# A decoder layer in float32: upper halves cast to float32r by ScalarE, and another order of loads and steps

## What was changed

1. `wtop` and `xtop` go, with their buffers. ScalarE writes `whi` straight from the loaded weights, and `xhi` straight from the bank that `xt3` filled, ahead of its copy to `xn3T`; the conversion to float32r makes the upper half. GpSimd subtracts `whi` and `xhi` themselves. The cast to `xhi` on GpSimd goes.
2. At the start the first part of con moves to SP's queue, w_qkv to the head of ScalarE's queue, and x tiles 4 to 7 ahead of the context.
3. The order of all engines but SP and the bank numbers are written anew.

```diff
     "ACT": """
-        xt.0.0 xt.1.0 xt.2.0 xt.3.0 cdft.0.0 vtr.0.0 cproj.0.0 vtr.0.1 whi.0.0 whi.0.1 vtr.1.0 vtr.1.1 cdft.1.0 cdft.2.0 exp.0.0
...
+        xt.0.0 xt.1.0 xt.2.0 cdft.0.0 vtr.0.0 cproj.0.0 whi.0.0 whi.0.1 whi.0.2 whi.0.3 vtr.0.1 cdft.1.0 vtr.1.0 vtr.1.1
...
             sp.dma_start(x_sb[:, 0:2, :], xv[:, 0:2, :]).then_inc(ld_x0, 16)
-            sp.dma_start(wqkv_sb[:], w_qkv).then_inc(ld_wqkv, 16)
+            sp.dma_start(con[:, 0:C_FWD], consts[:, 0:C_FWD]).then_inc(ld_id, 16)
             sp.dma_start(x_sb[:, 2:4, :], xv[:, 2:4, :]).then_inc(ld_x1, 16)
+            sp.dma_start(x_sb[:, 4:TILES, :], xv[:, 4:TILES, :]).then_inc(ld_x, 16)
             sp.dma_start(c_sb[:, 0:4, :], cv[:, 0:4, :]).then_inc(ld_c0, 16)
-            sp.dma_start(x_sb[:, 4:TILES, :], xv[:, 4:TILES, :]).then_inc(ld_x, 16)
             sp.dma_start(c_sb[:, 4:TILES, :], cv[:, 4:TILES, :]).then_inc(ld_c, 16)
...
-                    pool.wait_ge(wtop_ready, part + 1)
-                    nc.gpsimd.tensor_tensor(wlo[:, two], wup_sb[:, two], wtop[:, two].bitcast(F32), ALU.subtract).then_inc(wlo_ready, 1)
+                    pool.wait_ge(whi_ready, part + 1)
+                    nc.gpsimd.tensor_tensor(wlo[:, two], wup_sb[:, two], whi[:, two].bitcast(F32), ALU.subtract).then_inc(wlo_ready, 1)
                 if name == "xsp":
-                    pool.wait_ge(xtop_ready, a + 1)
+                    pool.wait_ge(xhi_ready, a + 1)
+                    pool.wait_ge(done["xt3"], a + 1)
...
-                    nc.gpsimd.tensor_copy(xhi[:, a % 2, :], xtop[:, a % 2, :].bitcast(F32)).then_inc(xhi_ready, 1)
-                    nc.gpsimd.tensor_tensor(xlo[:, a % 2, :], xn3T[:, a % 2, :], xtop[:, a % 2, :].bitcast(F32),
+                    nc.gpsimd.tensor_tensor(xlo[:, a % 2, :], xn3T[:, a % 2, :], xhi[:, a % 2, :].bitcast(F32),
...
-            act.dma_start(con[:, 0:C_FWD], consts[:, 0:C_FWD]).then_inc(ld_id, 16)
+            act.dma_start(wqkv_sb[:], w_qkv).then_inc(ld_wqkv, 16)
...
+                        act.wait_ge(full["up"], EXPERTS * (a - 1))
+                    nc.scalar.copy(xhi[:, a % 2, :], psum(name, a)[:, 0:2 * P]).then_inc(xhi_ready, 1)
                     nc.scalar.copy(xn3T[:, a % 2, :], psum(name, a)[:, 0:2 * P]).then_inc(done[name], 1)
...
-                    act.wait_ge(wtop_ready, part + 1)
-                    nc.scalar.copy(whi[:, two], wtop[:, two].bitcast(F32)).then_inc(whi_ready, 1)
+                    act.wait_ge(ld_up, 16)
+                    nc.scalar.copy(whi[:, two], wup_sb[:, two]).then_inc(whi_ready, 1)
...
-                    nc.vector.tensor_single_scalar(xtop[:, a % 2, :], xn3T[:, a % 2, :].bitcast(U32), HIGH,
-                                                   ALU.bitwise_and).then_inc(xtop_ready, 1)
...
-                    nc.vector.tensor_single_scalar(wtop[:, two], wup_sb[:, two].bitcast(U32), HIGH, ALU.bitwise_and).then_inc(wtop_ready, 1)
```

114 lines of the change are left out of this document (52 added, 62 removed).

## The computation

```python
    x = x + _L0_attn_ref(_layernorm(x, axis=-1), L0_attn_Wqkv, L0_attn_bqkv, L0_attn_Wo, L0_attn_bo)
    x = x + _L0_xattn_ref(_layernorm(x, axis=-1), ctx_1024, ctx_1024, L0_xattn_wq, L0_xattn_wk, L0_xattn_wv, L0_xattn_wo)
    x = x + _L0_ffn_ref(_layernorm(x, axis=-1), L0_ffn_gate_w, L0_ffn_w_up, L0_ffn_w_down, L0_ffn_expert_bias)
...
            def body(acc, ew):
                e, wu, wd = ew
                w_t = jnp.sum(jnp.where(sel == e, top_scores, 0.0), axis=-1)
                xe = xf * w_t[:, None]
                h = jnp.square(jax.nn.relu(xe @ wu.T))
                return (acc + h @ wd.T, None)
```

## Where the time went without the edit

| SP's queue | KB | ScalarE's queue | KB |
|---|---|---|---|
| x tiles 0, 1 | 128 | con, first 132 columns (identity) | 66 |
| w_qkv | 192 | rows (biases) for all partitions | 260 |
| x tiles 2, 3 | 128 | con, transform | 64 |
| context tiles 0 to 3 | 256 | w_mid (all middle weights) | 324 |
| x tiles 4 to 7 | 256 | | |
| context tiles 4 to 7 | 256 | | |

### Its profile

How to read it: one execution, slowest core, us unless ns; L and a number is a source line. 1 busy time by engine, 2 the same in 40 slices (tenths; PEclk the granted TensorE clock), 3 DMA queues, 4 the chain that set the end, 5 groups by cost and what they waited for, 6 DMA issues and landing times.

```text
span 133.4 us, 4223 instructions
## 1 busy us (share of the span) xinstructions
PE 120.1 (90%) x1668; PEld 103.1 (77%) x1668; DVE 98.5 (74%) x328; ACT 59.5 (45%) x132; POOL 37.6 (28%) x71
## 2 busy tenths in 40 slices
PE   6989869989998995687799999999999999999991
PEld 2346738867886874576587998989999999999991
DVE  1259899999999999999994799866455942554431
ACT  2213435836477342372538932614533360715250
POOL 8289773380020024104555320070022000000000
PEclk9999999999999999999999999999999999999999
...
DMA packets 4867, 8.44 MB, mean 63 GB/s; under 512 B 344, under 2 KB 3824, under 8 KB 4208
## 3 DMA queue, kind: packets, MB, share of 16 engines
...
HBM read 7.63 MB, written 0.55 MB: 61 GB/s over the span
## 4 chain that ended last, share of the span: by engine, by line
PE 48%; DVE 31%; DMA 10%; issue 6%; SPq 2%; ACT 1%; DVEq 0%
PE ps L901 22%; PE ps L890 17%; DMA c_sb<-ctxt 5%; DVE low L528 5%; DVE feat L517 4%; DMA wup_sb<-w_up 4%; DVE negm L522 4%; DVE onat L536 2%; DVE topi L580 2%; PE ps L867 2%; DVE wtop L627 1%; DVE topv L573 1%; DVE vals L545 1%; PE ps L859 1%; DVE nat L506 1%
## 5 line engine op out<-in xcount | busy, mean ns | idle before, releaser
L669 DVE SCALAR_TENSOR_TENSOR rel<-ps,wb_sb 128x512 f32<-128x512 f32 x32 | 21.7, 686 | 13.0 <-PE ps L890 8.6
L901 PE MATMUL ps<-wdn_sb,hid 128*128 128x128 f32 x256 | 30.3, 275 | 0.0
L901 PEld LDWEIGHTS ps<-wdn_sb,hid 128*128 128x128 f32 x256 | 29.4, 192 | 0.0
L452 ACT ACTIVATE hid<-rel 128x512 f32<-128x512 f32 x32 | 20.0, 635 | 16.3 <-DVE rel L669 13.5
L890 PE MATMUL ps<-xhi,whi 128*128 128x256 f32 x64 | 19.2, 301 | 0.1
L890 PE MATMUL ps<-xhi,wlo 128*128 128x256 f32 x64 | 17.8, 278 | 0.0
L890 PE MATMUL ps<-xlo,whi 128*128 128x256 f32 x64 | 17.8, 278 | 0.0
L890 PEld LDWEIGHTS ps<-xhi,whi 128*128 128x128 f32 x64 | 12.1, 188 | 1.1 <-issue 1.0
L315 POOL TENSOR_SCALAR rstd<-mv 128x2 f32<-128x2 f32 x12 | 2.6, 219 | 34.2 <-DVE mv L478 34.0
L890 PEld LDWEIGHTS ps<-xlo,whi 128*128 128x128 f32 x64 | 12.1, 189 | 0.0
L890 PEld LDWEIGHTS ps<-xhi,wlo 128*128 128x128 f32 x64 | 12.0, 188 | 0.0
...
## 6 DMA issues: line engine op xcount, KB each, us to landing
...
```

The source lines that it names most:

```text
L452: nc.scalar.activation(hid[:, a % 3, :], rel[:, a % 2, :], ACT.Square).then_inc(done["sq"], 1)
L669: nc.vector.scalar_tensor_tensor(rel[:, a % 2, :].rearrange("p (c t) -> p c t", c=2), psum("up", a).rearrange("p (c t) -> p c t", c=2), 0. ...
L901: last = mm(acc_ps[:, D * t:D * (t + 1)], hid[:, a % 3, 2 * P * half + P * t:2 * P * half + P * (t + 1)], wdn_sb[:, e, half, :], start=(e ...
```

## A guess before measuring

VectorE was taken to bound the kernel from the loads' end to about 65 us, TensorE from wt.0 on. Front 2.6 (1.94 + 1.04 less 0.35), middle 0, turn 0.3: 2.9 us gained, 132.5 us, range 131.4 to 134.4.

## Timing with the edit

| | us |
|---|---|
| the changed kernel, median of 20 executions | 136.40 (133.74 to 139.58) |
| the kernel before, 20 executions beside it | 135.78 (134.99 to 137.52) |
| forecast | 132.5 (131.4 to 134.4) |
| the profiled execution of the changed kernel; its span | 136.96; 135.2 |

The account below looks back on a forecast made before the run.

Parts of the forecast that it names:

- term 2: At the start: x lands at 8.4 us, qkv.0.0 begins at 9.84, gain 1.04 us, between 0.6 and 1.6.
- the middle: From 30 to 65 us: nothing removed, only the order changes, so 0 us, with 0.5 either way.
- the clock: TensorE's granted clock, read as 1.00 (2.4 GHz) in every stage shown; no gain or loss was set for it.
- rival C: Feed-forward start: TensorE waits for ovT behind ScalarE's longer queue, 4.2 us lost, 136.7 us; chance 0.06.
- Term 1: Weight masks in front: VectorE loses four wtop instructions and a wait for the up weights, 1.94 us, all on the chain.
- rival A: At the start: the new loads don't help, x lands at 9.7 as before, 133.4 us; chance 0.15.
- The cap at smax.1.0: End of the front: ScalarE's casts delay chunk 1's scores to 24.4 us, VectorE stands 0.35, front yields 2.6.
- E: ScalarE's casts of raw weights or from a bank run slower, twice as slow giving 134.6 us; chance 0.03.
- B: In front: ScalarE's casts bind harder through slower handovers or up weights half a microsecond later, 134.0 us; chance 0.15.
- Term 3: xtop and the turn to TensorE around wt.0: filled idle time gains 0.3 us, between -0.5 and 0.9.

Follow-up runs that it names:

- masks_only: The kernel before, with whi cast by ScalarE from the raw weights, no wtop, and GpSimd subtracting whi: 134.35 us, ratio 0.993.
- masks_new_loads: masks_filled with the new loads and nothing else changed: 133.84 us, ratio 0.988.
- split_new_loads: split_order with the new loads: 133.42 us.
- filled: The changed kernel with the old loads, and five matmuls of zeros on TensorE in front of pt.3.0: 134.83 us, ratio 0.992.
- after_again: The changed kernel run once more, nothing altered: 137.16 us, ratio 1.014.
- after_old_middle: The changed kernel with the old order from 41 to 65 us, and seven matmuls of zeros in two TensorE waits: 134.97 us.
- split_order: The kernel before with all the change's casts, the new order only behind about 65 us, and seven matmuls of zeros: 133.39 us, ratio 0.985.
- masks_filled: masks_only with three matmuls of zeros in front of g.0.0 and four in front of corr.1.0: 133.86 us.

## Review

### Why the prediction was wrong

What failed are three steps: the gain of the start (term 2, 1.04 us, of which at most 0.15 reached smax.1.0 where the loads could be told apart), the middle (0, measured 1.0 us lost to the order, and 1.8 more where the clock fell), and the clock, taken as 1.00 throughout.

**Direction.** I gave 0.88 to faster by over 0.5%. The median of all executions is 0.6 us above before; with the clock full the changed kernel is 1.3 us below, at 134.13 within my range but with less than half the gain. That 136.40 lies near rival C's 136.7 is chance: C's mechanism did not occur.

**Term 1 (1.94 us)** held at its place: 1.97 us at smax.1.0 in masks_only. What failed is the sentence that all of it is on the chain up to the end: 1.37 us arrive at wt.0, because TensorE had been only 0.11 us ahead of VectorE at pv.1.1 and could move by 1.35, and the chain of waits does not say how close the second engine is. The premise that VectorE alone holds the stretch up to wt.0 went with it. The chain by engines, first before, then in the changed kernel:

```profile
PE 48%; DVE 31%; DMA 10%; issue 6%; SPq 2%; ACT 1%; DVEq 0%
```

```profile
PE 70%; DMA 11%; DVE 9%; issue 3%; ACT 3%; SPq 2%; DVEq 0%
```

In the changed kernel's first trace it runs on TensorE from 20.7 us on, but for a few handovers, up to top.0.0 at 47.8; in its second trace VectorE has 17% of the chain, still half of what it had before.

**Term 2 (1.04 us)** failed twice. By its own working (11.13 less qkv.0.0 less 0.25) it was -0.1 in the first trace (10.98, near rival A's 11.13 but not by A's mechanism, since VectorE did not wait for x tiles 4 to 7 at 9.62) and 0.6 in the second (10.27, with x tiles 4 to 7 at 8.90, the later bound that I had set). In the first, x tiles 2 and 3, which had let TensorE go on at 7.77 before, came at 8.49, and the new order put cent.0.0 behind them. And where the start did come earlier, by 1.06 us in masks_new_loads and 0.90 in split_new_loads, 0.15 us and nothing were left of it at smax.1.0: GpSimd, which now waits for the identity until 6.45, and TensorE's stop for its instructions took it. Both of these kernels have the old order in front; with the new one VectorE waited 0.20 us for GpSimd, and the stop was 0.17 and 0.29 us. I had priced the identity's move at nothing, and the stop stood in the trace of before, 0.63 us long in front of the last matmuls of score.1.1; I walked past it, pricing TensorE by its matmuls.

**The cap at smax.1.0 (24.4)** came at 26.41 and 25.11. The casts were as priced (2.18 us for four), so E fell. B's mechanism, a late landing (17.90 instead of 16.1), was there in the first trace; against the second (16.38) it cost 0.6 us, of which VectorE's wait at smax.1.0 is 0.52, and the later start another 0.7. In the second trace the cap did not bind at all: VectorE came without a wait at 25.11 where I had it alone at 24.06, 0.43 of the difference from its start and 0.40 from two waits of 0.20 us at 14.86 and 16.89, for GpSimd and for its own last ft. The step behind B that failed is that the same bytes land at the same time: with x tiles 4 to 7 ahead of the context the up weights came at 17.0 or later in five of nine traces.

**The middle (0, or 0.5 either way)** is the largest miss. From smax.1.0 to nm3.0.0 the kernel before takes 32.59 us, 34.81 with the 2.22 of moved work. filled, with its clock held, takes 35.83: 1.0 us lost to the order. after_again takes 37.67: another 1.8 us, the clock behind the 1.54 us of idle time. after_old_middle takes 35.13. VectorE's idle time in that stretch is 0.41 us before, 0.60 in after_old_middle, 1.03 in filled and 2.84 in after_again. I had written that a badly placed wait would cost, and did not walk w8.0, smax.3 and sub.3.0 against pt.3.0 as I had walked the front.

**Term 3 (0.3 us)** was the gain up to wt.0 and in the idle time behind it. From nm3.0.0 to wt.0 split_order takes 6.68 us and masks_filled 6.78, so 0.1; the second copy makes gate.0.0 wait 0.74 instead of 0.46 us. Behind wt.0 it is 0.5, so the term is 0.6 in all, twice its size and within its bounds.

**Rival C** went the other way: TensorE was busy for 8.00 of the 8 us from 72 to 80, where it had 0.31 us idle before, and the new tail is 0.5 us shorter than the old. I had put that into term 3 and taken too small a part of it.

**The clock** was in none of my cases. I had written 1.00 in every stage, from one execution, and took it for a property of the kernel; the kernel before itself had it in 55 of 105. In the profiled execution the ledger closes: front 0.63 gained, then 1.71 lost up to nm3.0.0 and 1.27 up to wt.0 at a clock of 0.79, 0.53 gained in the tail, 1.82 lost in all, the difference of the two last adds.
